# GpSimd's subtractions for the low parts of context and A, issued as three, three and two instructions each

## The chip, the cores and the metric

One Trainium2 chip, one of its cores. The metric is the device time of one execution in microseconds (us). Each time stands for whole executions of the program; the profile is of one further execution.

## What is computed

A cross-attention layer and a mixture-of-experts feed-forward layer behind it, both with a residual, all in float32. The change touches the attention alone:

```python
x   = x + xattn(layernorm(x), ctx)          # 32 batches, 56 queries, 1500 context rows, 16 heads
sim = (q k^T) / 8;  attn = softmax(sim);  out = attn v;  y = out Wo + bo
x   = x + ffn(layernorm(x))                 # 8 experts, the best 2 of each row, and a shared expert
```

## The kernel before

**The attention.** The kernel folds the projections of queries and keys into one matrix, so that a batch has a stationary operand A (128 x 896: 16 heads by 56 queries), which is multiplied with the transposed context ctxT (128 x 1500). A and the context are split into a high part, rounded to the format that TensorE multiplies fast, and a low part, which is the difference between the value and its high part. A product is then three matmuls: high by high, high by low, low by high (lines 700 to 702 for the scores, 721 to 723 for the values).

**Tiles and steps.** The 896 rows of a batch are 7 tiles of 128. Two batches make a pair, so a pair has 14 steps, n = 0 to 13, and there are 16 pairs. Pairs 0, 1 and 15 are written out, pairs 2 to 14 are a loop. Each engine has its own list of instructions in a fixed order; engines meet at semaphores alone. In step n TensorE makes the scores of tile n (lines 700 to 702), then a part of the value products of earlier tiles (lines 721 to 723), then it transposes the probabilities of tile n-1 (line 738, four transposes for each third). VectorE finds the maxima (line 1206) and subtracts for the low part of the transposed probabilities (line 1183). ScalarE makes the exponentials (line 1021) and the high parts of the probabilities (line 1035), and copies results out of the accumulator Ups into U (lines 1043 and 1044).

**GpSimd.** In each step it scales the probabilities of a tile, in thirds of 500 columns (line 634, here called the normalisation of the step), and TensorE's transposes wait for it third by third. Beside it GpSimd makes the splits for the batches, through two helpers: `round_hi` (line 457) and `rest_lo` (line 460), the subtraction. In the first batch of a pair they stand at these steps: ctxT's high part at n = 0 and its low part at n = 1, both for the next batch; A's both parts at n = 2, for the next batch; the context's high part at n = 3 and its low part at n = 4, for this batch. In the second batch they stand at n = 7, 8, 9, 10 and 11. In each step the split comes ahead of the normalisation. Some small work for the routing stands on GpSimd too: at n = 10 and 12 a Newton iteration (lines 518 and 520), at n = 12 two scatters ahead of it (line 545), at n = 13 a row normalisation behind the step's normalisation (line 526), for whose result TensorE waits with one transpose (line 771).

**What waits for the subtractions.** TensorE's scores wait for `ctxT_split` and `A_split` at the first tile of a batch; its value products wait for `ctx_split` at the first chunk of a batch, in steps 5 and 12. SyncE starts the next load into the one buffer `raw` when a subtraction has read it:

```python
rest_lo(ctxT_lo[u][:], raw[:, 0:M], ctxT_hi[u][:]).then_inc(ctxT_split, 1)
...
pool.wait_ge(ctxT_split, b + 2)
pool.sem_inc(raw_free, 1)
```

The first batch's A is subtracted ahead of all steps, as four instructions of 224 columns, one for each group of heads that ScalarE has copied.

Of the kernel before, what the change touches and what calls it, by code (L numbers as in the profile page):

```python
# [18 lines left out]
B, NQ, D, M = 32, 56, 128, 1500  # L19
SCALE = DH ** -0.5  # L20
EPS = 1e-5
ROWS = HEADS * NQ
TILES = ROWS // P
KP, KC = 125, 12
QUADS, CQ = 3, 4
THIRD = M // 3
# [50 lines left out]
def build_kernel(nc, x_tok, ctx, ctxT, wq, wk, wv, woT, bo, gate_wT, guT, dT, out):  # L77
    with ExitStack() as st:
        def sb(stack, name, shape, dt=F32):
            return stack.enter_context(nc.sbuf_tensor(name, shape, dt))  # L80
# [4 lines left out]
        def sem(name):  # L85
            return st.enter_context(nc.semaphore(name))
# [36 lines left out]
        ctxT_hi, ctxT_lo, ctx_hi, ctx_lo, A_hi, A_lo = ([None, None] for _ in range(6))  # L123


        with ExitStack() as early:
# [5 lines left out]
            raw = sb(early, "raw", [P, KC * D])  # L132
# [74 lines left out]
        ctxT_split, ctx_split, A_split = sem("ctxT_split"), sem("ctx_split"), sem("A_split")  # L207
# [55 lines left out]
        def first(k):  # L263
            return isinstance(k, int) and k == 0
# [4 lines left out]
        def no_next(k):  # L269
            return isinstance(k, int) and k >= PAIRS - 1  # L270
# [10 lines left out]
        def after_two(k):  # L281
            return not (isinstance(k, int) and k < 2)
# [166 lines left out]
        def _(pool):  # L449
            def held(sem, value):  # L450

                if not isinstance(value, int) or value > 0:
                    pool.wait_ge(sem, value)
                    pool.sem_inc(pool_held, 1)

            def round_hi(out, in_):
                nc.gpsimd.tensor_scalar(out, in_, 1.0, 1.0, ALU.mult, ALU.mult).then_inc(pool_hi, 1)

            def rest_lo(out, in_, hi):
                return nc.gpsimd.tensor_tensor(out, in_, hi.bitcast(F32), ALU.subtract)  # L460


            def split_T_hi(b, u, loads):
                pool.wait_ge(raw_loaded, 16 * loads)
                held(s_ready, 3 * TILES * (b - 1))
                round_hi(ctxT_hi[u][:], raw[:, 0:M])

            def split_T_lo(u, his):
                pool.wait_ge(pool_hi, his)
                rest_lo(ctxT_lo[u][:], raw[:, 0:M], ctxT_hi[u][:]).then_inc(ctxT_split, 1)  # L470

            def split_A(k, u, his):
                pool.wait_ge(A_copied, AEV * k + AEV)
                held(s_ready, 3 * TILES * (2 * k + u - 1))
                src = A_raw[:, u, :, :].rearrange("p h q -> p (h q)")
                round_hi(A_hi[u][:], src)
                pool.wait_ge(pool_hi, his)
                rest_lo(A_lo[u][:], src, A_hi[u][:]).then_inc(A_split, 1)

            nc.gpsimd.memset(eps[:], EPS).then_inc(eps_ready, 1)  # L480
            nc.gpsimd.memset(ident[:], 0.0).then_inc(ident_zero, 1)
# [15 lines left out]
                           allow_small_or_imprecise_dtypes=True).then_inc(tables_ready, 1)  # L497
            split_T_hi(0, 0, 1)
            split_T_lo(0, 1)
            pool.wait_ge(ctxT_split, 1)  # L500
            pool.sem_inc(raw_free, 1)
            for j in range(AEV):
                pool.wait_ge(A_copied, j + 1)
                heads = slice(j * HPE, j * HPE + HPE)
                rows = slice(j * HPE * NQ, (j + 1) * HPE * NQ)
# [3 lines left out]
            def residual(q):  # L509
                pool.wait_ge(res_loaded, 16 * q + 16)  # L510
                pool.wait_ge(loaded_rows, 32)
                nc.gpsimd.tensor_tensor(x_res[:], x_res[:], bo_rows[:], ALU.add).then_inc(res_ready, 1)

            def newton(q, n):

                if n == 0:
                    held(r_var_ready, q + 1)
                nc.gpsimd.tensor_scalar(r_term[:], r_rstd[:], r_rstd[:, 0:1], r_half[:, 0:1], ALU.mult, ALU.mult).then_inc(r_term_made, 1)
                held(r_term_made, NEWTON * q + n + 1)
                nc.gpsimd.tensor_scalar(r_rstd[:], r_term[:], 1.5, r_rstd[:, 0:1], ALU.add, ALU.mult).then_inc(r_rstd_ready, 1)  # L520
                held(r_rstd_ready, NEWTON * q + n + 1)

            def row_normalised(q):
                held(r_rstd_ready, NEWTON * q + NEWTON)
                held(xs_sent, 32 * q)
                nc.gpsimd.tensor_scalar(xw[:, 0, 0:D], x1_row[:], r_mv[:, 0:1], r_rstd[:, 0:1], ALU.subtract,
                                        ALU.mult).then_inc(x2_ready, 1)

            def second_row(q):

                held(x2_ready, q + 1)
                nc.gpsimd.tensor_copy(xw[:, 1, 0:D], xw[:, 0, 0:D]).then_inc(ids_copied, 1)
                nc.gpsimd.tensor_copy(xw[:, :, IDCOL:IDCOL + 1].bitcast(I32), ids[:, :, bass.ds(q, 1)]).then_inc(ids_copied, 1)

            def keep(q):
                held(x2T_copied, q + 1)
                nc.gpsimd.tensor_copy(xnT[:, slot(q)], x2T[:]).then_inc(x2T_kept, 1)

            def scatter(q):
                pool.wait_ge(xs_cleared, 32 * (TQ + 1))  # L540
                pool.wait_ge(ids_copied, 2 * q + 2)
                pool.wait_ge(weights_ready, q + 1)
                held(slots_ready, q + 1)
                for c in range(2):
                    pool.indirect_dma_start(out=xs_dram, out_offset=bass.IndirectOffsetOnAxis(ap=slot_at[:, c:c + 1], axis=0),
                                            in_=xw[:, c, :], in_offset=None).then_inc(xs_sent, 16)
# [39 lines left out]
            def step(k, n):  # L586
                u, i = n // TILES, n % TILES
                b, nu = 2 * k + u, 1 - u
                if n == 12 and after_two(k):
                    scatter(k - 2)  # L590
                if n == 5 and not first(k):
                    residual(k - 1)
                if n == 0 and after_two(k):
                    second_row(k - 2)
                if n == 1 and after_two(k):
                    keep(k - 2)
                if n == 13 and not first(k):
                    if isinstance(k, int) and k == 1:
                        pool.wait_ge(tables_ready, 6)
                    row_normalised(k - 1)  # L600
                if no_next(k) and n == 5:
                    table_constants()
                last_batch = no_next(k) and u == 1
                his = 3 * b + 1 if not last_batch else 3 * b - 1
                loads = 2 * b + 1 if not last_batch else 2 * b
                if not last_batch:
                    if i == 0:
                        split_T_hi(b + 1, nu, loads + 1)
                    if i == 1:
                        split_T_lo(nu, his + 1)  # L610
                        pool.wait_ge(ctxT_split, b + 2)
                        pool.sem_inc(raw_free, 1)
                    if i == 2:
                        split_A(k + u, nu, his + 2)
                if i == 3:
                    pool.wait_ge(raw_loaded, 16 * (loads + 2))
                    held(pv_done, 2 * b - 2)
                    round_hi(ctx_hi[u][:], raw[0:KP, :].rearrange("p (c d) -> p c d", c=KC))
                if i == 4:
                    pool.wait_ge(pool_hi, his + 3)  # L620
                    rest_lo(ctx_lo[u][:], raw[0:KP, :].rearrange("p (c d) -> p c d", c=KC), ctx_hi[u][:]).then_inc(ctx_split, 1)
                    pool.wait_ge(ctx_split, b + 1)
                    pool.sem_inc(raw_free, 1)
                if n == 10 and not first(k):
                    newton(k - 1, 0)
                    newton(k - 1, 1)
                if n == 12 and not first(k):
                    newton(k - 1, 2)
                g = k * STEPS + n
                held(rec_done, g + 1)  # L630
                pr = probs[n % 2]
                for t in range(3):
                    c = slice(t * THIRD, t * THIRD + THIRD)
                    nc.gpsimd.tensor_scalar(pr[:, c], pr[:, c], rec_sum[:, n % 2:n % 2 + 1], 1.0, ALU.mult, ALU.mult).then_inc(norm_done, 1)  # L634
# [25 lines left out]
            for r in range(SL):  # L660
                if r == SCATTER_AT:
                    scatter(PAIRS - 1)
                for c in X2_AT.get(r, ()):
# [6 lines left out]
                    in_=y_sb[r % YB][:], in_offset=None).then_inc(y_sent[r % YB], 16)  # L670
            for g in (0, 3, 1):
                t0, n = GROUPS[g]
                t = slice(t0, t0 + n)
# [8 lines left out]
            t = slice(t0, t0 + n)  # L682
# [270 lines left out]
        def _(act):  # L953
# [108 lines left out]
            def x2_round(n):  # L1062
                act.wait_ge(x2T_kept, EARLY_PAIRS)
                act.wait_ge(A_made, AEV * PAIRS)
                hi, _, x = span(n)
                nc.scalar.activation(hi, x, ACT.Copy).then_inc(x2_rounded, 1)
# [625 lines left out]
```

## Time and profile before

| what | value |
|---|---|
| median of 3 runs | 1504.05 us (1502.41 to 1504.2) |
| the profiled execution, its own time | 1504.64 us |
| its span, first to last instruction | 1502.8 us |
| mean granted TensorE clock | 0.996 |
| busy: TensorE / its weight loads | 1480.0 us / 1334.6 us |
| busy: VectorE / GpSimd / ScalarE | 1122.5 us / 1020.9 us / 959.1 us |

Busy times are unions of the instructions' spans. Matmuls are pipelined and their ends are modelled, so a span that is all busy is not TensorE at its peak. The time of an execution lies 1.84 us above its span here.

### The profile page before, as it was taken

Reading aid. Unit: us, or ns where it says so; the run is one execution under the profiler, and the core shown is the slowest. Engines: PE = TensorE matmul, PEld = TensorE weight load, DVE = VectorE, ACT = ScalarE, POOL = GpSimd, SP = SyncE. Lnnn points to the kernel's source line nnn. Section 1 sums busy time; section 2 is a strip of 40 time slices with the busy share of each in tenths; the row PEclk is TensorE's granted clock in tenths of the full one; section 3 lists DMA queues with packets and bytes.
Section 4 is the critical chain, followed back from the end, with each engine's and each line's share of the span. In section 5 each row is a group of like instructions: output and inputs, shape, how many; then the busy total and the mean of one; then the engine's idle time right before and its main releaser. Section 6 shows DMA issues by size and latency. Waiting matters only on the chain.

```text
span 1502.8 us, 31417 instructions
## 1 busy us (share of the span) xinstructions
PE 1480.0 (98%) x8994; PEld 1334.6 (89%) x8994; DVE 1122.5 (75%) x2770; ACT 959.1 (64%) x2414; POOL 1020.9 (68%) x1172
## 2 busy tenths in 40 slices
PE   8999999999999999999999999999999999999998
PEld 6889999898989899898989999898989999888898
DVE  6777777778687777878687777778687777776677
ACT  4666666666566675666566665656666666757665
POOL 4666676758676766758576776758576776747664
PEclk9999999999999999999999999999999999999999
DMA  8555110111011110111011110111011110105122
GB/s 157 95 98 99 58 42 25 45 44 32 33 47 41 47 41 23 44 44 36 29 46 41 47 41 23 44 44 40 28 43 41 47 41 27 42 25 167 47 61 97
DMA packets 62290, 77.79 MB, mean 52 GB/s; under 512 B 19424, under 2 KB 50384, under 8 KB 62240
## 3 DMA queue, kind: packets, MB, share of 16 engines
q1 hardware_dynamic: 60096, 73.01, 17.1%
q0 software_dynamic: 2144, 4.16, 0.9%
q8 instruction: 26, 0.43, 0.1%
q14 instruction: 24, 0.20, 0.0%
HBM read 63.24 MB, written 13.91 MB: 51 GB/s over the span
## 4 chain that ended last, share of the span: by engine, by line
PE 94%; POOL 1%; DMA 1%; DVE 1%; issue 1%; ACT 1%; SPq 0%; POOLq 0%; ACTq 0%; DVEq 0%
PE turned L738 19%; PE Ups L721 10%; PE Ups L723 10%; PE S L700 10%; PE Ups L722 10%; PE S L701 10%; PE S L702 10%; PE misc L765 4%; PE misc L753 4%; PE Ups L901 1%; PE turned L880 1%; PE S L870 1%; PE S L872 1%; PE S L871 1%; POOL probs L634 1%
## 5 line engine op out<-in xcount | busy, mean ns | idle before, releaser
L1021 ACT ACTIVATE probs<-S,small 128x500 f32<-128x500 f32 x672 | 449.9, 673 | 433.8 <-DVE small L1210 433.8
L634 POOL TENSOR_SCALAR probs<-probs,small 128x500 f32<-128x500 f32 x672 | 447.8, 683 | 369.9 <-DVE small L1195 352.2
L1183 DVE TENSOR_TENSOR pT_lo<-turned,pT_hi 125x512 fp32r<-125x512 f32 x672 | 450.7, 684 | 202.2 <-ACT pT_hi L1035 201.4
L1206 DVE TENSOR_REDUCE small<-S 128x1 f32<-128x500 f32 x672 | 450.7, 677 | 108.2 <-PE S L702 105.9
L1035 ACT ACTIVATE pT_hi<-turned 125x512 fp32r<-125x512 f32 x672 | 376.7, 601 | 44.1 <-PE turned L738 40.3
L738 PEld LDWEIGHTS turned<-ident,probs 128*125 128x125 f32 x2688 | 327.9, 187 | 15.9 <-POOL probs L634 3.0
L738 PE MATMUL turned<-ident,probs 128*125 128x128 f32 x2688 | 332.7, 273 | 3.4 <-DVE pT_lo L1183 2.3
L721 PE MATMUL Ups<-pT_hi,ctx_hi 125*128 125x512 f32 (+1 forms) x768 | 283.4, 369 | 1.8 <-issue 0.9
L700 PE MATMUL S<-ctxT_hi,A_hi 128*128 128x500 f32 x672 | 279.6, 416 | 2.2 <-POOL A_lo L460 1.8
L723 PE MATMUL Ups<-pT_hi,ctx_lo 125*128 125x512 f32 (+1 forms) x768 | 280.7, 366 | 0.0
L722 PE MATMUL Ups<-pT_lo,ctx_hi 125*128 125x512 f32 (+1 forms) x768 | 278.5, 363 | 0.0
L702 PE MATMUL S<-ctxT_hi,A_lo 128*128 128x500 f32 x672 | 261.5, 389 | 0.0
L701 PE MATMUL S<-ctxT_lo,A_hi 128*128 128x500 f32 x672 | 261.3, 389 | 0.0
L721 PEld LDWEIGHTS Ups<-pT_hi,ctx_hi 125*128 125x128 f32 x768 | 144.2, 188 | 27.1 <-issue 8.9
L722 PEld LDWEIGHTS Ups<-pT_lo,ctx_hi 125*128 125x128 f32 x768 | 145.0, 189 | 19.0
L723 PEld LDWEIGHTS Ups<-pT_hi,ctx_lo 125*128 125x128 f32 x768 | 144.0, 188 | 17.3
L702 PEld LDWEIGHTS S<-ctxT_hi,A_lo 128*128 128x128 f32 x672 | 126.6, 188 | 25.1
L700 PEld LDWEIGHTS S<-ctxT_hi,A_hi 128*128 128x128 f32 x672 | 127.3, 189 | 20.7 <-issue 2.6
L701 PEld LDWEIGHTS S<-ctxT_lo,A_hi 128*128 128x128 f32 x672 | 127.7, 190 | 17.3
L1021 ACT ACTIVATION_READ_ACCUMULATOR probs<-S,small 128x1 f32 x672 | 133.0, 198 | 0.0
L460 POOL TENSOR_TENSOR ctx_lo<-raw,ctx_hi 125x1536 fp32r<-125x1536 f32 x32 | 111.4, 3482 | 0.0
L460 POOL TENSOR_TENSOR ctxT_lo<-raw,ctxT_hi 128x1500 fp32r<-128x1500 f32 x32 | 109.4, 3418 | 0.1
(226 smaller groups left out, 1518.9 us busy)
## 6 DMA issues: line engine op xcount, KB each, us to landing
raw<-ctxT SPq DMA_DIRECT2D x32, 750.0 KB
raw<-ctx SPq DMA_DIRECT2D x32, 750.0 KB
x_by_rank<-template SPq DMA_DIRECT2D x14, 516.0 KB, 8.5
gu_raw<-guT SPq DMA_DIRECT2D x9, 352.0 KB, 5.8
xs<-x_by_rank SPq DMA_DIRECT2D x35, 65.0 KB, 1.9
d_raw<-dT SPq DMA_DIRECT2D x9, 192.0 KB, 5.8
y_back<-y_by_choice SPq DMA_DIRECT2D x6, 256.0 KB, 3.5
x_res<-x_tok SPq DMA_DIRECT2D x16, 56.0 KB, 7.0
```

Source lines behind the costliest of these rows:

```text
L634: nc.gpsimd.tensor_scalar(pr[:, c], pr[:, c], rec_sum[:, n % 2:n % 2 + 1], 1.0, ALU.mult, ALU.mult).then_inc(norm_done, 1)
L700: nc.tensor.matmul(out, A_hi[u][:, r], ctxT_hi[u][:, c], start=True, stop=False)
L701: nc.tensor.matmul(out, A_hi[u][:, r], ctxT_lo[u][:, c], start=False, stop=False)
L702: nc.tensor.matmul(out, A_lo[u][:, r], ctxT_hi[u][:, c], start=False, stop=True).then_inc(s_ready, 1)
L721: nc.tensor.matmul(out, ctx_hi[u][:, c, :], pT_hi[half][:, c, :], start=(c == 0), stop=False)
L722: nc.tensor.matmul(out, ctx_hi[u][:, c, :], pT_lo[half][:, c, :], start=False, stop=False)
L723: mm = nc.tensor.matmul(out, ctx_lo[u][:, c, :], pT_hi[half][:, c, :], start=False, stop=(c == KC - 1))
L738: mm = nc.tensor.transpose(turned[q][0:KP, j, :], probs[(n - 1) % 2][:, c:c + KP], ident[:])
L1021: nc.scalar.activation(probs[n % 2][:, t * THIRD:t * THIRD + THIRD], S[:, t, 0:THIRD], ACT.Exp, bias=neg_max[:, n % 2:n % 2 + 1], accum_ou ...
L1035: nc.scalar.activation(pT_hi[half][:, q * CQ:q * CQ + CQ, place * P:place * P + P], turned[q][0:KP, :, :], ACT.Copy).then_inc(hi_done, 1)
L1183: nc.vector.tensor_tensor(pT_lo[half][:, c, r], turned[q][0:KP, :, :], pT_hi[half][:, c, r].bitcast(F32), ALU.subtract).then_inc(lo_done, 1)
L1206: nc.vector.tensor_reduce(part_max[:, t:t + 1], S[:, t, 0:THIRD], AX.X, ALU.max).then_inc(pmax_done, 1)
```

## The change

Every low part is still made by the same subtraction of the same numbers on GpSimd. `split_T_lo` makes ctxT's in three instructions of 500 columns, `split_A` A's in two of 448, and the step makes the context's in three of 512. The semaphore is raised by the last of them alone. The first batch's four subtractions for A stay as they are.

```diff
+            def rest_parts(out, in_, hi, parts):
+
+                for p in parts:
+                    ins = rest_lo(out(p), in_(p), hi(p))
+                return ins
...
             def split_T_lo(u, his):
                 pool.wait_ge(pool_hi, his)
-                rest_lo(ctxT_lo[u][:], raw[:, 0:M], ctxT_hi[u][:]).then_inc(ctxT_split, 1)
+                thirds = [slice(t * THIRD, t * THIRD + THIRD) for t in range(3)]
+                rest_parts(lambda c: ctxT_lo[u][:, c], lambda c: raw[:, c], lambda c: ctxT_hi[u][:, c], thirds).then_inc(ctxT_split, 1)
...
                 pool.wait_ge(pool_hi, his)
-                rest_lo(A_lo[u][:], src, A_hi[u][:]).then_inc(A_split, 1)
+                halves = [slice(0, ROWS // 2), slice(ROWS // 2, ROWS)]
+                rest_parts(lambda c: A_lo[u][:, c], lambda c: src[:, c], lambda c: A_hi[u][:, c], halves).then_inc(A_split, 1)
...
                 if i == 4:
                     pool.wait_ge(pool_hi, his + 3)
-                    rest_lo(ctx_lo[u][:], raw[0:KP, :].rearrange("p (c d) -> p c d", c=KC), ctx_hi[u][:]).then_inc(ctx_split, 1)
+                    rows = raw[0:KP, :].rearrange("p (c d) -> p c d", c=KC)
+                    quads = [slice(c * CQ, c * CQ + CQ) for c in range(QUADS)]
+                    rest_parts(lambda c: ctx_lo[u][:, c, :], lambda c: rows[:, c, :], lambda c: ctx_hi[u][:, c, :], quads).then_inc(ctx_split, 1)
```

On GpSimd in steps 1 and 2 of a pair of the loop, the order before the change reads as follows (`probs` is the normalisation; ISA and REGISTER_ALU rows are waits and their counting):

```order
L460 TENSOR_TENSOR ctxT_lo<-raw,ctxT_hi 128x1500
L611 REGISTER_ALU
L453 REGISTER_ALU
L634 TENSOR_SCALAR probs<-probs,small 128x500 x3
L473 ISA
L457 TENSOR_SCALAR A_hi<-A_raw 128x896
L477 REGISTER_ALU
L460 TENSOR_TENSOR A_lo<-A_raw,A_hi 128x896
```

The same place with the change, where the lines behind the helper have moved down by 6 to 10:

```order
L460 TENSOR_TENSOR ctxT_lo<-raw,ctxT_hi 128x500 x3
L619 REGISTER_ALU
L453 REGISTER_ALU
L644 TENSOR_SCALAR probs<-probs,small 128x500 x3
L480 ISA
L457 TENSOR_SCALAR A_hi<-A_raw 128x896
L484 REGISTER_ALU
L460 TENSOR_TENSOR A_lo<-A_raw,A_hi 128x448 x2
```

Nothing has changed places and no wait has come between the parts. On GpSimd in steps 11 to 13 of the last pair, before the change:

```order
L460 TENSOR_TENSOR ctx_lo<-raw,ctx_hi 125x1536
L634 TENSOR_SCALAR probs<-probs,small 128x500 x3
L545 DMA x_by_rank<-xw,slot_at 15232x130 x2
L518 TENSOR_SCALAR r_term<-r_rstd,r_half 112x1
L520 TENSOR_SCALAR r_rstd<-r_term,r_rstd 112x1
L634 TENSOR_SCALAR probs<-probs,small 128x500 x3
L526 TENSOR_SCALAR xw<-x_row,r_mv,r_rstd 112x128
```

And with the change:

```order
L460 TENSOR_TENSOR ctx_lo<-raw,ctx_hi 125x512 x3
L644 TENSOR_SCALAR probs<-probs,small 128x500 x3
L553 DMA x_by_rank<-xw,slot_at 15232x130 x2
L526 TENSOR_SCALAR r_term<-r_rstd,r_half 112x1
L528 TENSOR_SCALAR r_rstd<-r_term,r_rstd 112x1
L644 TENSOR_SCALAR probs<-probs,small 128x500 x3
L534 TENSOR_SCALAR xw<-x_row,r_mv,r_rstd 112x128
```

Here too only the subtraction's row is another; the normalisations, the scatters, the Newton step and the row normalisation follow it in the old order. The lists of the other engines hold the same rows as before.

## Rows read from the trace of the kernel before

**Rows 1.** The page: busy time, share of the span, instructions

```profile
PE 1480.0 (98%) x8994; PEld 1334.6 (89%) x8994; DVE 1122.5 (75%) x2770; ACT 959.1 (64%) x2414; POOL 1020.9 (68%) x1172
```

**Rows 2.** Windows, steady stretch: length, busy (count) of PE, PEld, DVE, ACT, POOL; clock; DMA

```profile
280.00:1340.00 1060.00, 1059.25 (x6405) 954.88 (x6404) 803.77 (x1957) 684.57 (x1738) 737.35 (x843) 1.00 0.11 39
```

**Rows 3.** The page: the chain that ended last, by engine

```profile
PE 94%; POOL 1%; DMA 1%; DVE 1%; issue 1%; ACT 1%; SPq 0%; POOLq 0%; ACTq 0%; DVEq 0%
```

**Rows 4.** Waits of TensorE: us in total, times, longest

```profile
PE turned L738 <- DVE pT_lo L1183: 2.3, 2, 1.2
PE S L700 <- POOL A_lo L460: 1.8, 1, 1.8
...
PE misc L771 <- POOL xw L526: 1.1, 1, 1.1
PE turned L738 <- POOL probs L634: 1.1, 1, 1.1
```

**Rows 5.** Lines by form, GpSimd: count, busy us, mean ns, idle before

```profile
L460 POOL TENSOR_TENSOR ctxT_lo<-raw,ctxT_hi 128x1500 fp32r<-128x1500 f32 x32 | 109.4, 3418 | 0.1
L460 POOL TENSOR_TENSOR A_lo<-A_raw,A_hi 128x896 fp32r<-128x896 f32 x31 | 65.2, 2104 | 2.6
...
L457 POOL TENSOR_SCALAR ctxT_hi<-raw 128x1500 fp32r<-128x1500 f32 x32 | 46.3, 1446 | 14.4 <-DMA raw<-ctxT 14.4
```

**Rows 6.** Timeline of GpSimd at the start: start us, us, instruction, [idle before]

```profile
16.47 3.36 POOL L460 TENSOR_TENSOR ctxT_lo<-raw,ctxT_hi 128x1500 fp32r<-128x1500 f32 x1
20.00 1.91 POOL L460 TENSOR_TENSOR A_lo<-A_raw,A_hi 128x224 fp32r<-128x224 f32 x3 [0.18 <-POOL ctxT_lo L460]
22.27 0.75 POOL L460 TENSOR_TENSOR A_lo<-A_raw,A_hi 128x224 fp32r<-128x224 f32 x1 [0.36 <-ACT A_raw L958]
```

**Rows 7.** Timeline of GpSimd, normalisations of steps 1 to 4, one pair

```profile
708.84 1.99 POOL L634 TENSOR_SCALAR probs<-probs,small 128x500 f32<-128x500 f32 x3 [0.36 <-POOL ctxT_lo L460]
...
713.97 2.00 POOL L634 TENSOR_SCALAR probs<-probs,small 128x500 f32<-128x500 f32 x3
...
719.41 2.00 POOL L634 TENSOR_SCALAR probs<-probs,small 128x500 f32<-128x500 f32 x3 [0.94 <-DVE small L1195]
...
725.75 2.00 POOL L634 TENSOR_SCALAR probs<-probs,small 128x500 f32<-128x500 f32 x3 [0.91 <-DVE small L1195]
```

**Rows 8.** Timeline of TensorE: transposes of steps 1 and 2, same pair

```profile
711.48 1.47 PE L738 MATMUL turned<-ident,probs 128*125 128x128 f32 x12
...
716.92 1.48 PE L738 MATMUL turned<-ident,probs 128*125 128x128 f32 x12
```

**Rows 9.** Timeline of GpSimd, steps 9 to 13 of the same pair

```profile
759.08 2.00 POOL L634 TENSOR_SCALAR probs<-probs,small 128x500 f32<-128x500 f32 x3 [0.37 <-DVE small L1195]
...
766.90 3.48 POOL L460 TENSOR_TENSOR ctx_lo<-raw,ctx_hi 125x1536 fp32r<-125x1536 f32 x1
...
776.42 2.00 POOL L634 TENSOR_SCALAR probs<-probs,small 128x500 f32<-128x500 f32 x3 [0.37 <-POOL r_rstd L520]
778.41 0.79 POOL L526 TENSOR_SCALAR xw<-x_row,r_mv,r_rstd 112x128 f32<-112x128 f32 x1
781.55 2.00 POOL L634 TENSOR_SCALAR probs<-probs,small 128x500 f32<-128x500 f32 x3 [2.35 <-DVE small L1195]
```

**Rows 10.** Timeline of ScalarE and TensorE, steps 12 and 13, same pair

```profile
770.73 0.48 ACT L1044 ACTIVATE U<-Ups 128x336 f32<-128x336 f32 x1
...
771.47 0.49 PE L721 MATMUL Ups<-pT_hi,ctx_hi 125*128 125x512 f32 x1
...
779.07 1.47 PE L738 MATMUL turned<-ident,probs 128*125 128x128 f32 x12
780.38 0.26 PE L771 MATMUL misc<-ident,xw 112*128 112x112 f32 x1
```

**Rows 11.** Timeline of GpSimd, step 12 of pair 2, its first scatter

```profile
267.83 1.19 POOL L545 DMA_INDIRECT x_by_rank<-xw,slot_at  x1 [3.18 <-issue]
...
271.50 2.00 POOL L634 TENSOR_SCALAR probs<-probs,small 128x500 f32<-128x500 f32 x3 [0.37 <-POOL r_rstd L520]
```

**Rows 12.** Timeline of GpSimd, step 13 of the last pair

```profile
1366.76 0.80 POOL L526 TENSOR_SCALAR xw<-x_row,r_mv,r_rstd 112x128 f32<-112x128 f32 x1 [2.13 <-DMA x_by_rank<-xw,slot_at]
```

**Rows 13.** VectorE's line 1183: count, duration ns min/median/max, first and last start

```profile
L1183 DVE TENSOR_TENSOR pT_lo<-turned,pT_hi x672: 669/681/694, 35.9 to 1372.3; 125x512 fp32r<-125x512 f32 x168
```

## The prediction, made before the changed kernel had run

> **What bounds the kernel now.** I read the busy times first, then the stretch of the loop, the chain, and TensorE's waits. TensorE is busy for 98% of the span and GpSimd for 68% [rows 1]. In the 1060 us between 280 and 1340 us TensorE lacks 0.75 us of being busy all the time [rows 2], and the chain of work that ended last is TensorE for 94% and GpSimd for 1% [rows 3]. So in the loop TensorE's own list sets the pace. All that TensorE waited for GpSimd in the whole run is three stalls, 1.8 + 1.1 + 1.1 = 4.0 us [rows 4]: one at the start, one in pair 2, one in the last pair. The change can matter in two ways only: it lengthens those three stalls, or it makes GpSimd so late in a step of the loop that a new stall comes.
>
> **What an added instruction costs.** The change adds two instructions for each of 32 subtractions of ctxT and 32 of the context, and one for each of 31 of A: 64 + 64 + 31 = 159. The nearest rows are the first batch's subtractions for A, the same operation of the same line in pieces of 224 columns: three in 1.91 us, 0.637 us each [rows 6]. Four would be 2.55 us, where one of 896 columns takes 2.10 us [rows 5]. Three added instructions cost 0.45 us, 0.15 us each. Bounds: below, nothing, if a piece's fixed part hid behind its neighbour; less than nothing is excluded, since the piece of 224 costs 2.84 ns a column and the whole of 896 2.35 ns. Above, two rows. The normalisation takes 2.00 us for three pieces of 500 [rows 7], and the rounding of 1500 in one piece 1.45 us [rows 5]: (2.00 - 1.45)/2 = 0.28 us. And if a piece had to wait for its predecessor as the normalisation of step 1 waits for the subtraction ahead of it, idle for 0.36 us [rows 7], it would cost 0.15 + 0.36 = 0.51 us. I take 0.15, the row of the same operation. A subtraction of ctxT or of the context then ends 0.30 us later and one of A 0.15 us, in all 159 x 0.15 = 24 us more of GpSimd's time, on an engine with over 480 us idle.
>
> **Where that lies beside other work in the loop.** I go through a pair's steps and ask how late GpSimd may be. Step 1: ctxT's subtraction is followed by the normalisation, complete at 708.84 + 1.99 = 710.83, and its transposes start at 711.48 [rows 7, 8]: 0.65 us of cover even for the last third, whose transposes come last; needed 0.30. Step 2: A's subtraction adds 0.15 to that, the normalisation is complete at 715.97 and the transposes start at 716.92 [rows 7, 8]: 0.95 us against 0.45. Step 3: the load of the context starts when ctxT has been subtracted, so it lands up to 0.30 us later and the rounding moves with it, but the normalisation behind it idles 0.94 us for VectorE anyway, and step 4's behind the context's subtraction 0.91 us [rows 7]. So the lateness is gone twice in the first batch. Step 9: 0.37 us of idle time for VectorE against 0.15 [rows 9]. Step 11 is the tight one: the context's subtraction ends at 766.90 + 3.48 = 770.38 [rows 9], and the value products that need it start at 771.47 behind ScalarE's copy, which ends at 770.73 + 0.48 = 771.21 [rows 10]. Until then a delay of the subtraction costs nothing: 0.83 us against 0.30. All of GpSimd's work from there to step 13 stands back to back, so it moves by 0.30 us: the normalisation of step 12 is complete at 778.42 against transposes at 779.07, 0.65 us; the row normalisation ends at 779.20 against its transpose at 780.38, 1.18 us [rows 9, 10]. The normalisation of step 13 then idles 2.35 us for VectorE [rows 9], which ends it. What it would cost without that cover: the subtraction's lateness beyond 0.83 us, once in each of 16 pairs.
>
> A rule from the Trainium skill speaks for more. Its "Perfetto Trace Analysis", section "Optimizing Scalar/DVE Operations", says that where such an engine isn't saturated but causes bubbles on others, breaking up its instructions may let work be completed sooner. By the trace the bubbles are 4.0 us in all [rows 4], and by the rule the sum would be at best 1504.64 - 4.0 = 1500.6 us, by the rows a little over 1504.64. The rule needs a consumer that can start on the first piece; here the diff raises the semaphore with the last piece alone.
>
> **Where nothing covers it.** Start: ctxT's first subtraction is followed by three quarters of A, and the fourth idles 0.36 us for ScalarE [rows 6]; 0.30 fits: 0 (at 0.28 a piece 0.56 - 0.36 = 0.20, at 0.51 0.66). Pair 2: the first scatter takes 3.18 us longer to issue than others, the normalisation starts at 271.50, and TensorE waits for it [rows 11, 4]. The context's subtraction stands ahead in the same unbroken row: +0.30 (0 if the scatter waits for something at a fixed time). Last pair: the row normalisation waits for the scatters' landing [rows 12], and the scatters stand behind the context's subtraction; TensorE waits 1.1 us for it [rows 4]: +0.30. Sum on the profiled execution's own time: 1504.64 + 0 + 0.30 + 0.30 = 1505.24 us. That execution lies 0.59 us above the median of 1504.05, so against the median the forecast is 1504.65, no change that can be measured. About 0.2%, 3.0 us, is what a measurement of this kernel can tell.
>
> **Rivals.** *A: each piece waits until its predecessor is complete.* At 0.51 us a piece the context's subtraction of step 11 ends 1.02 us later, 0.19 us beyond its cover, in 16 pairs 3.0 us; the three exposed places give 0.66 + 1.02 + 1.02 = 2.7 us; in all 1504.05 + 5.7 = 1509.8. For it: that idle time of 0.36 us is real [rows 7], and no row shows pieces of this size in the loop. Against: three quarters of A follow each other at 0.637 us, without room for such a wait [rows 6]. It passes 3.0 us from 0.44 us a piece on, where the three places give 0.52 + 0.88 + 0.88 = 2.3 us and the loop 16 x 0.05 = 0.8 us.
>
> *B: VectorE gets through sooner.* VectorE may be held up by a long instruction of GpSimd, and shorter ones would let it in between. Against: its 672 subtractions for the probabilities take 669 to 694 ns, whatever GpSimd does beside them [rows 13], where a wait of up to 3.4 us would stand out. And TensorE waited for them 2.3 us in the whole run [rows 4], so the gain is at most that: 1504.65 - 2.3 = 1502.3, within 0.2%. The Trainium skill's "SBUF — State Buffer", section "SBUF: two separate sides", has such a lock, held for a whole instruction, between GpSimd and a VectorE instruction with two inputs there; line 1183 has one input in PSUM, and by this rule of the Trainium skill it would go free, which agrees with its durations.
>
> *C: the breaking up releases TensorE's three stalls.* 1504.05 - 4.0 = 1500.0. Against: no semaphore is raised sooner. It would take an effect that no row shows.
>
> **How the numbers follow.** The forecast has 0.85: 1504.65 us; its own range goes from 1504.05 (nothing a piece) to 1505.4 (0.28 a piece: 0.20 + 0.56 + 0.56 = 1.3), and by the spread of the runs shown, 1.6 us down, from 1502.4. A has 0.09, B 0.02, C 0.04. Leaving out C and the far end of A, and taking in B, the range is 1502.2 to 1507.4, where the upper end is A at 0.44 us a piece, 1504.05 + 3.1 = 1507.1, and 0.3 us of spread. Within 0.2% holds the forecast and B: 0.87; slower is A: 0.09; faster is C: 0.04.
>
> **What the profile after would show.** Right: the line of `rest_lo` with pieces of 500, 512 and 448 columns at about 1.24, 1.26 and 1.13 us (the whole's time and 0.15 us a piece, divided), 24 us more GpSimd time, TensorE busy for all but a microsecond of the loop, and no new kind of TensorE wait for GpSimd. The normalisations of steps 3, 4, 8 and 13 idle shorter for VectorE, by up to 0.3 us. The stalls in pair 2 and in the last pair are about 0.3 us longer. Wrong: pieces that start with a gap between them (A), a wait of line 721 on the context's low part in each pair, or matmuls that go at another pace while GpSimd works, which I have no row for.

## The result, and the profile after

The changed kernel takes 1499.28 us (median of 6 runs, 1496.02 to 1500.43), the kernel before 1504.18 us in the same session (6 runs, 1502.41 to 1505.5). The ratio is 0.9963 with a 95% interval from 0.9953 to 0.9974: faster by 4.9 us, 0.37%. The prediction was no measurable change, 1504.65 us, and its range ended at 1502.2, so it foresaw neither that there is a gain nor its size. The profiled execution of the changed kernel took 1499.04 us, with a span of 1497.1 us.

The page's busy times, in the form of [rows 1]:

```profile
PE 1476.4 (99%) x8994; PEld 1332.7 (89%) x8994; DVE 1121.7 (75%) x2770; ACT 959.0 (64%) x2414; POOL 1043.3 (70%) x1331
```

GpSimd works 22.4 us longer in 159 more instructions (the prediction had 24 us), and the kernel is faster all the same. So the gain isn't GpSimd's own work becoming shorter. The pieces cost what was said: the subtraction's line in the changed kernel, with count, duration in ns (least, median, most) and first and last start, answers to [rows 5].

```profile
L460 POOL TENSOR_TENSOR ctxT_lo<-raw,ctxT_hi x96: 1236/1266/1337, 16.4 to 1292.2; 128x500 fp32r<-128x500 f32 x96
L460 POOL TENSOR_TENSOR ctx_lo<-raw,ctx_hi x96: 1258/1283/1316, 48.5 to 1350.6; 125x512 fp32r<-125x512 f32 x96
L460 POOL TENSOR_TENSOR A_lo<-A_raw,A_hi x66: 646/1144/1164, 20.3 to 1297.9; 128x448 fp32r<-128x448 f32 x62, 128x224 fp32r<-128x224 f32 x4
```

Predicted were 1.24, 1.26 and 1.13 us. The loop kept its pace too. Its steady stretch, with the columns of [rows 2]:

```profile
280.00:1335.00 1055.00, 1054.25 (x6378) 951.18 (x6377) 799.47 (x1948) 681.41 (x1731) 751.76 (x964) 1.00 0.11 39
```

TensorE lacks 0.75 us there, as before. At any point of the loop the two traces differ by a constant: the transposes at 711.48 [rows 8] stand at 706.58 now, and the value product at 771.47 [rows 10] at 766.57, both 4.90 us earlier. So what was gained was gained ahead of the loop's steady rounds. TensorE's waits, in the form of [rows 4] (total, times, longest), say which two:

```profile
PE S L710 <- POOL A_lo L460: 1.8, 1, 1.8
...
PE turned L748 <- DVE pT_lo L1193: 1.2, 1, 1.2
PE misc L781 <- POOL xw L534: 1.0, 1, 1.0
```

The start's stall is as long as before and the last pair's 0.1 us shorter. One of the two stalls for VectorE's `pT_lo` has gone (2.3 us in two, now 1.2 in one), and the stall for `probs` in pair 2 has gone whole (1.1 us).

**The first place: pair 0, at 39 us.** This is VectorE's timeline of the kernel before around it (start us, us, instruction):

```profile
32.36 3.47 DVE L1220 CAST tri_r<-tri 112x112 fp32r<-112x112 f32 x1
35.75 0.20 DVE L1221 CAST ones_r<-ones 112x112 fp32r<-112x112 f32 x1
```

Two casts of the same size: one takes 0.20 us, the other 3.47. Here is what GpSimd does meanwhile in the kernel before:

```profile
32.35 3.40 POOL L460 TENSOR_TENSOR ctxT_lo<-raw,ctxT_hi 128x1500 fp32r<-128x1500 f32 x1
```

The cast starts and ends with the subtraction. In the changed kernel VectorE's timeline has these rows:

```profile
32.77 1.21 DVE L1230 CAST tri_r<-tri 112x112 fp32r<-112x112 f32 x1
33.90 1.29 DVE L1231 CAST ones_r<-ones 112x112 fp32r<-112x112 f32 x1
```

and GpSimd's this one, its three thirds taken together:

```profile
32.66 3.68 POOL L460 TENSOR_TENSOR ctxT_lo<-raw,ctxT_hi 128x500 fp32r<-128x500 f32 x3
```

Each cast now lasts as long as one third. Two casts take 2.42 us instead of 3.59, and VectorE is 1.2 us further. The Trainium skill's "SBUF — State Buffer", section "SBUF: two separate sides", has GpSimd's lock on a shared port held for a whole instruction against VectorE's operations in a fast mode that uses two ports; that the casts end with GpSimd's pieces agrees with it (3.47 us with the whole, 1.21 and 1.29 with thirds). Whether the casts ran in such a mode, no row shows. Behind the casts in VectorE's list stand the maxima of the next tile and the `pT_lo` of the last, and TensorE's transposes wait for `pT_lo`. In the kernel before, TensorE reads:

```profile
39.49 1.82 PE L738 MATMUL turned<-ident,probs 128*125 128x128 f32 x8 [1.04 <-DVE pT_lo L1183]
40.97 0.77 PE L700 MATMUL S<-ctxT_hi,A_hi 128*128 128x500 f32 x1
41.53 0.62 PE L701 MATMUL S<-ctxT_lo,A_hi 128*128 128x500 f32 x1
```

and in the changed kernel, for the same instructions:

```profile
38.05 1.95 PE L748 MATMUL turned<-ident,probs 128*125 128x128 f32 x12
39.76 0.47 PE L710 MATMUL S<-ctxT_hi,A_hi 128*128 128x500 f32 x1
40.07 0.39 PE L711 MATMUL S<-ctxT_lo,A_hi 128*128 128x500 f32 x1
```

From the first transpose to the next tile's scores it takes 3.21 us before (37.76 to 40.97) and 1.71 now. The score matmuls after the stall are slow in this trace of before (0.62 us where 0.39 is usual): the stretch from 39 to 44 us, with the columns of [rows 2], has a granted clock of 0.66 there,

```profile
39.00:44.00 5.00, 4.50 (x17) 3.87 (x17) 3.00 (x7) 3.88 (x10) 4.92 (x6) 0.66 0.38 123
```

where the engine had sat idle for 1.04 us just ahead and part of the stretch ran at the lower level of 1.2 GHz; with the change it is 1.00:

```profile
39.00:44.00 5.00, 4.87 (x31) 3.97 (x30) 4.08 (x10) 4.04 (x11) 4.78 (x6) 1.00 0.48 140
```

That slow stretch costs another 0.8 us (the nine score matmuls with their gap: 40.97 to 44.18, now 39.76 to 42.17). A drop at this place isn't in every profile in which a cast is held for the whole subtraction (e2_pad32 has it, e3_pad128 and e8_no_ctxT_pieces haven't), so of pair 0's 2.2 us some is chance of this one profile.

**The second place: pair 2, at 268 us.** The scatter of [rows 11] had 3.18 us of "issue" ahead of it ("issue" is time in which an engine waits for nothing that the profile shows). In the changed kernel GpSimd's timeline reads:

```profile
260.76 2.00 POOL L644 TENSOR_SCALAR probs<-probs,small 128x500 f32<-128x500 f32 x3 [0.36 <-POOL ctx_lo L460]
262.93 1.19 POOL L553 DMA_INDIRECT x_by_rank<-xw,slot_at  x1 [0.18 <-issue]
...
266.61 2.00 POOL L644 TENSOR_SCALAR probs<-probs,small 128x500 f32<-128x500 f32 x3 [0.37 <-POOL r_rstd L528]
```

3.00 us of the wait have gone. Among GpSimd's waits (total, times, longest) the scatters' line stood so before,

```profile
POOL x_by_rank L545 <- issue: 10.4, 31, 3.2
```

and stands so now:

```profile
POOL x_by_rank L553 <- issue: 7.5, 31, 0.3
```

One wait of 31 was long, and the other 30 have 0.24 us on average. TensorE ran 2.70 us less late at the next tile: 1.11 us of stall, and the rest in transposes that came in pieces and in the row normalisation's transpose behind them. The scatter's code waits for semaphores, but the profile shows none that ended this wait; VectorE's cast of `slot_at`, the one that it names at another scatter, was complete at 258.2 us. The DMA view has something else. For 264.6 to 267.9 us, inside the wait of the kernel before, it lists by queue the packets, the MB and the share of 16 engines:

```profile
q1 hardware_dynamic: 100, 0.50, 37.1%
q14 instruction: 1, 0.01, 0.6%
```

Queue 14 brings instructions; the page of the changed kernel has 25 packets for the whole run (24 before), of more than one engine, as e2_pad32 shows below:

```profile
q14 instruction: 25, 0.20, 0.0%
```

0.20 MB in 25 packets is 8 KB each. One such packet lands at 265.8 us in the kernel before, while GpSimd stands still, and none in the 8 us ahead. In the changed kernel it lands at 249.7 us, while GpSimd has a row of work before it. So the reading is: GpSimd had run to the end of the instructions it held, and stood until the next block came. The change puts 32 instructions ahead of that scatter (2 in the first ctxT, 10 each in pairs 0, 1 and 2), so the block ends elsewhere. In later rounds of the loop no such packet comes between about 266 and 1280 us and no such wait, which fits a loop whose body is fetched once.

Together: 2.2 us in pair 0, 2.7 us in pair 2, and 0.8 us in the tail, where the traces differ in which stretches had the lower clock and in one wait for a load (1.4 us before, 2.1 now); the tails of all ten profiles lie up to 2.8 us apart, so 0.8 us there may be chance. That makes 5.7 us between the two spans, 4.9 us between the medians.

### The profile page after: what moved, and what is told of

Same layout as the page of the kernel before. It is cut to its first block, busy times and chain, and to the rows that moved or that the text cites. A ratio compares the mean times of both kernels' runs of the same rounds, so it can differ in the third digit from the quotient of the medians.

```text
span 1497.1 us, 31576 instructions
## 1 busy us (share of the span) xinstructions
PE 1476.4 (99%) x8994; PEld 1332.7 (89%) x8994; DVE 1121.7 (75%) x2770; ACT 959.0 (64%) x2414; POOL 1043.3 (70%) x1331
## 4 chain that ended last, share of the span: by engine, by line
PE 94%; DMA 1%; POOL 1%; DVE 1%; issue 1%; ACT 1%; SPq 1%; POOLq 0%; ACTq 0%; DVEq 0%
PE turned L748 19%; PE Ups L731 11%; PE Ups L733 10%; PE Ups L732 10%; PE S L710 10%; PE S L711 10%; PE S L712 10%; PE misc L775 4%; PE misc L763 4%; PE Ups L911 1%; PE turned L890 1%; PE S L880 1%; PE S L881 1%; PE S L882 1%; DMA raw<-ctxT 1%
## 5 line engine op out<-in xcount | busy, mean ns | idle before, releaser
L712 PE MATMUL S<-ctxT_hi,A_lo 128*128 128x500 f32 x672 | 261.7, 389 | 0.0
L460 POOL TENSOR_TENSOR ctx_lo<-raw,ctx_hi 125x512 fp32r<-125x512 f32 x96 | 120.5, 1286 | 0.0
L460 POOL TENSOR_TENSOR ctxT_lo<-raw,ctxT_hi 128x500 fp32r<-128x500 f32 x96 | 118.7, 1264 | 0.1
```

What stands on the lines that cost most here:

```text
L712: nc.tensor.matmul(out, A_lo[u][:, r], ctxT_hi[u][:, c], start=False, stop=True).then_inc(s_ready, 1)
```

## The experiments

Two theories were left to tell apart after the traces. The one: the gain is two side effects, VectorE's casts that are held for a shorter time and a block of instructions that ends elsewhere. The rival: the pieces themselves help, since GpSimd's work in smaller pieces lets others through or lets a consumer start sooner, all along the kernel. In the expectations, "the change" is the kernel after. The kernel before had a median of 1504.41 us (30 runs) beside the first four and 1504.07 us (23 runs) beside the last four.

**The casts moved, nothing split (e1_casts_early).**

```diff
+            dve.wait_ge(tables_ready, 6)
+            nc.vector.tensor_copy(tri_r[:], tri[:]).then_inc(tri_rounded, 1)
+            nc.vector.tensor_copy(ones_r[:], ones[:]).then_inc(tri_rounded, 1)
             dve.wait_ge(loaded_x0, 16)
...
-                if first(k) and n == 1:
-                    dve.wait_ge(tables_ready, 6)
-                    nc.vector.tensor_copy(tri_r[:], tri[:]).then_inc(tri_rounded, 1)
-                    nc.vector.tensor_copy(ones_r[:], ones[:]).then_inc(tri_rounded, 1)
```

> The kernel before, with VectorE's two casts (tri_r, ones_r) moved from step 1 of pair 0 to the head of VectorE's list, where GpSimd is idle. No subtraction is split. Theory of the held cast (the 3.47 us cast waits for the whole subtraction of ctxT beside it): pair 0 gets 2 to 2.6 us shorter, the stall of 3.18 us at the first scatter of pair 2 stays; about 1501.9 us. Rival, the pieces themselves help somewhere: no change, 1504.2 us.

Measured: 1501.86 us (11 runs), ratio 0.9981 [0.9972, 0.999], 2.55 us less. VectorE's timeline of this kernel:

```profile
3.01 0.22 DVE L1160 CAST tri_r<-tri 112x112 fp32r<-112x112 f32 x1 [3.01 <-POOL carry L496]
3.15 0.21 DVE L1161 CAST ones_r<-ones 112x112 fp32r<-112x112 f32 x1
```

Both casts take what one of them took before, and of TensorE's 2.3 us of waits for `pT_lo` one of 0.5 us is left. The wait in pair 2 stays, as its scatter on GpSimd shows:

```profile
263.88 1.19 POOL L545 DMA_INDIRECT x_by_rank<-xw,slot_at  x1 [2.84 <-issue]
```

So the casts alone are worth about half of the gain, with no subtraction split.

**32 instructions that do nothing, nothing split (e2_pad32).**

```diff
+        idle = sb(st, "idle", [P, 128], mybir.dt.uint8)
...
+            for j in range(32):
+                nc.gpsimd.memset(idle[:, j:j + 1], 0)
             split_T_hi(0, 0, 1)
```

> The kernel before, with 32 tiny memsets of an unused tile added to GpSimd's list in its idle time ahead of the first subtraction: as many instructions as the change adds ahead of the first scatter of pair 2. No subtraction is split. Theory of the instruction block (the 3.18 us are a wait for GpSimd's next instructions, and 32 more ahead move the place where a block ends): the stall at the first scatter goes, 2.7 us, pair 0 stays as it was; about 1501.5 us. Rival, the pieces themselves shorten the stall: it stays, 1504.2 us.

Measured: 1500.89 us (11 runs), ratio 0.9973 [0.9964, 0.9981], 3.52 us less than before. The scatter of pair 2 on GpSimd:

```profile
264.52 1.19 POOL L548 DMA_INDIRECT x_by_rank<-xw,slot_at  x1 [0.17 <-issue]
```

The packet lands at 250.0 us here, and TensorE gets 2.73 us earlier through pair 2. Of the twelve instruction packets between 20 and 266 us, three come earlier than in the kernel before (68.4 is now 33.1, 190.1 is 169.2, 265.8 is 250.0), and the nine others stay within 0.5 us. Only GpSimd's list has changed, so these three are GpSimd's. A cast is still held (VectorE reached the first ahead of the subtraction, so they took 0.42 and 3.46 us), both stalls for `pT_lo` are as they were (2.2 us), and the clock drops at 39 us here too (0.66 from 39 to 44 us). A kernel with 32 instructions more and nothing else is faster: the place in the instruction stream decides, not what the instructions do.

**128 of them (e3_pad128).** The edit is shown against the experiment before.

```diff
-            for j in range(32):
+            for j in range(128):
```

> As the one before, with 128 memsets: 8192 bytes if an instruction has 64 (the size of a packet of the instruction queue that lands inside the stall). Theory of the instruction block: the blocks end at the same places of the loop as before, so the stall of about 3.2 us stands at the first scatter of pair 2 again; 1504.2 us. If any shift cures it: the stall is gone as with 32, about 1501.5 us.

Measured: 1503.96 us (12 runs), ratio 0.9997 [0.9984, 1.0009], no gain. The scatter again, and the instruction queue between 264.6 and 268.2 us:

```profile
268.13 1.19 POOL L548 DMA_INDIRECT x_by_rank<-xw,slot_at  x1 [2.98 <-issue]
```

```profile
q14 instruction: 1, 0.01, 0.5%
```

With 128 more the wait is back, and one packet more has come at the start (at 5.0 us). So the ends of blocks lie a whole fraction of 128 instructions apart: 32 move the end, 128 move it onto the same place, which leaves 64 or 128. The Trainium skill's "Runtime: NRT & Kernel Launch", section "Instruction fetch mechanics", has instructions come in blocks, with the cost of crossing one mostly hidden. That agrees with the packet at 249.7 us of the changed kernel, behind which no wait is seen, and not with the one here, with 2.98 us in the open (3.18 in the kernel before). The packets measured are of 8 KB where the page of the Trainium skill has 16 KiB for a block; the measurement decides.

**Both, nothing split (e4_casts_pad32).**

```diff
+            dve.wait_ge(tables_ready, 6)
+            nc.vector.tensor_copy(tri_r[:], tri[:]).then_inc(tri_rounded, 1)
+            nc.vector.tensor_copy(ones_r[:], ones[:]).then_inc(tri_rounded, 1)
             dve.wait_ge(loaded_x0, 16)
...
+            for j in range(32):
+                nc.gpsimd.memset(idle[:, j:j + 1], 0)
             split_T_hi(0, 0, 1)
```

(The tile `idle` and the four lines taken out are as in the first two experiments.)

> The casts moved and 32 memsets added, no subtraction split. The two theories together: both gains, 1504.2 - 2.3 - 2.7 = 1499.2 us, at or a little below the changed kernel, since GpSimd saves the 22 us of the pieces but nobody waits for them. Rival, that the pieces are needed: clearly above the changed kernel's 1499.3 us.

Measured: 1498.71 us (6 runs), ratio 0.9961 [0.9948, 0.9974], 5.70 us less; the sum of the two apart is 2.55 + 3.52 = 6.07 us. Its scatter:

```profile
261.06 1.19 POOL L548 DMA_INDIRECT x_by_rank<-xw,slot_at  x1 [0.16 <-issue]
```

Without one split subtraction this kernel is as fast as the changed one (0.9963 [0.9953, 0.9974]; the intervals lie on each other). That decides against the rival: if the pieces helped all along the kernel, this one would have to lack that help. Its casts took 1.10 and 1.03 us at the head of the list, not 0.22 and 0.21 as in the first experiment: the 32 memsets run beside them, one behind the other, from 2.92 to 4.04 us, and the casts end at 4.11 and 4.18. So many short instructions in a row can hold a cast too; nobody waited for it there.

**The changed kernel with 96 more, 128 in all (e5_after_pad96).**

```diff
+            for j in range(96):
+                nc.gpsimd.memset(idle[:, j:j + 1], 0)
             split_T_hi(0, 0, 1)
```

(The tile `idle` is added as before.)

> The changed kernel with 96 tiny memsets of an unused tile ahead of GpSimd's first subtraction: with the change's own 32 that is 128 instructions ahead of the first scatter. All subtractions are in pieces. Theory of the instruction block: the stall of about 3 us at the first scatter of pair 2 is back although the pieces are there, pair 0's gain stays; 1499.3 + 2.7 = about 1502.0 us. Rival, the pieces cure the stall: no stall, 1499.3 us.

Measured: 1501.72 us (11 runs), ratio 0.999 [0.9979, 1.0], so by the medians 2.55 of the 4.9 us are given back, by the ratios (0.999 against 0.9963) about 4. The wait is back too:

```profile
265.17 1.19 POOL L556 DMA_INDIRECT x_by_rank<-xw,slot_at  x1 [2.95 <-issue]
```

Its packet lands at 263.1 us. TensorE's stall for `probs` in pair 2 is back as well, with 1.2 us.

**One subtraction alone, in six parts (e6_one_in_six).** The kernel before, where only ctxT's subtraction in step 1 of pair 0 is split.

```diff
-                rest_lo(ctxT_lo[u][:], raw[:, 0:M], ctxT_hi[u][:]).then_inc(ctxT_split, 1)
+                n = 6 if isinstance(his, int) and his == 2 else 1
+                for c in (slice(t * M // n, (t + 1) * M // n) for t in range(n)):
+                    ins = rest_lo(ctxT_lo[u][:, c], raw[:, c], ctxT_hi[u][:, c])
+                ins.then_inc(ctxT_split, 1)
```

> The kernel before with one subtraction alone in pieces: that of ctxT in step 1 of pair 0, in six of 250 columns. Theory of the held cast: a cast waits for the one piece that runs beside it, so the two casts take about 0.7 us each (before 3.47 and 0.20, with thirds 1.21 and 1.29); pair 0 gets about 2 us shorter; a stall of about 3 us stays at or a few instructions ahead of the first scatter of pair 2; about 1501.9 us. Rival, the casts are held by something else: they keep their 3.5 us in all, 1504.2 us.

Measured: 1500.33 us (7 runs), ratio 0.9969 [0.9958, 0.998], 3.74 us less, more than any theory had for it. The casts did what was expected:

```profile
33.47 0.70 DVE L1223 CAST tri_r<-tri 112x112 fp32r<-112x112 f32 x1
34.09 0.75 DVE L1224 CAST ones_r<-ones 112x112 fp32r<-112x112 f32 x1
```

The hold goes with the length of GpSimd's instruction: 3.47, 1.21 and 0.70 us for the whole, a third and a sixth. What missed is pair 2, where a wait of about 3 us was to stay. GpSimd's timeline:

```profile
261.25 2.00 POOL L637 TENSOR_SCALAR probs<-probs,small 128x500 f32<-128x500 f32 x3 [0.66 <-POOL ctx_lo L460]
...
264.06 1.19 POOL L548 DMA_INDIRECT x_by_rank<-xw,slot_at  x1 [0.81 <-issue]
```

Five instructions more are enough: the packet comes at 261.7 us, while the normalisation of 2.00 us runs, so part of the fetch is hidden behind it, and 0.81 + (0.66 - 0.36) = 1.1 us are left in the open. TensorE gained 2.09 us in pair 2, which fits a time below the expected one. How few instructions would do wasn't tried.

**The changed kernel with the casts moved as well (e7_after_casts_early).**

```diff
+            dve.wait_ge(tables_ready, 6)
+            nc.vector.tensor_copy(tri_r[:], tri[:]).then_inc(tri_rounded, 1)
+            nc.vector.tensor_copy(ones_r[:], ones[:]).then_inc(tri_rounded, 1)
             dve.wait_ge(loaded_x0, 16)
```

(The four lines of step 1 are taken out as in the first experiment.)

> The changed kernel with VectorE's two casts moved to the head of its list. Theory of the held cast: thirds still leave 2.4 us in the casts where 0.3 would do, so pair 0 gains a little more, 1 to 1.5 us; about 1498.2 us, the same as the kernel with casts moved and 32 memsets. Rival, thirds have already given all: 1499.3 us.

Measured: 1499.41 us (5 runs, 1496.78 to 1503.05), ratio 0.9964 [0.995, 0.9977]. It shows no further gain, and is inconclusive: in the profiled run, the slowest of the five, the first load came 3 us later, so that GpSimd's first rounding had

```profile
18.03 1.44 POOL L457 TENSOR_SCALAR ctxT_hi<-raw 128x1500 fp32r<-128x1500 f32 x1 [15.05 <-DMA raw<-ctxT]
```

and TensorE's stall at the start was 5.0 us where the other profiles have 1.7 to 3.3. The casts took 0.22 and 0.21 us.

**The changed kernel with ctxT whole (e8_no_ctxT_pieces).**

```diff
-                thirds = [slice(t * THIRD, t * THIRD + THIRD) for t in range(3)]
-                rest_parts(lambda c: ctxT_lo[u][:, c], lambda c: raw[:, c], lambda c: ctxT_hi[u][:, c], thirds).then_inc(ctxT_split, 1)
+                rest_lo(ctxT_lo[u][:], raw[:, 0:M], ctxT_hi[u][:]).then_inc(ctxT_split, 1)
```

> The changed kernel with ctxT's subtractions whole again (A and the context stay in pieces): 18 instructions more than before ahead of the first scatter, and the whole subtraction of ctxT beside the casts. Theory of the two causes: pair 0 loses its gain (casts 3.7 us in all), the block ends 18 instructions ahead of the scatter, where GpSimd has work queued, so the stall is gone or hidden; about 1501.5 us. If pair 0's gain came from other pieces: 1499.3 us.

Measured: 1501.08 us (11 runs), ratio 0.9984 [0.9975, 0.9994]: 1.9 us of the gain are given back by the medians (4.90 less 2.99), 3 by the ratios. VectorE's cast is held again:

```profile
32.67 2.96 DVE L1229 CAST tri_r<-tri 112x112 fp32r<-112x112 f32 x1
```

and the scatter, 18 instructions behind its old place, is not (0.18 us of issue). The clock didn't drop at 39 us in this profile, and TensorE came through pair 0 only 0.6 us later than in the changed kernel's. The medians carry the verdict here, the one profile doesn't.

The kernel with the casts early and the block's end moved is the best version found; that it beats the changed kernel isn't shown.

## Why the prediction was wrong, point by point

- **The step that failed:** "The change can matter in two ways only: it lengthens those three stalls, or it makes GpSimd so late in a step of the loop that a new stall comes." It left out two ways. Work of another engine can be held while a GpSimd instruction lasts (the casts), and instructions added anywhere ahead move the place at which an engine runs out of instructions. By the medians the runs put 2 to 4 us on each: the casts 2.55 us where they alone were moved and 1.9 us where they are held again in the changed kernel, the block's end 3.52 and 2.55 us in the same way.
- **"Pair 2: +0.30".** It went the other way by 2.70 us in the profiled runs. The 3.18 us "issue" of [rows 11] was taken as a property of the scatter that moves with the work ahead of it. By the padded kernels it was a wait for instructions. GpSimd's waits had the sign: one of 31 was long, the others 0.24 us on average, so it was no property of the instruction. The text gave the other case a bracket, "0 if the scatter waits for something at a fixed time", and no rival.
- **"Last pair: +0.30".** TensorE's stall is 1.0 us, not 1.4. Measured against the loop's shift of 4.90 us, the last normalisation of step 12 starts 0.28 us later (1356.84 before, 1352.22 now) but the row normalisation only as early as before:

```profile
1361.85 0.80 POOL L534 TENSOR_SCALAR xw<-x_row,r_mv,r_rstd 112x128 f32<-112x128 f32 x1 [1.97 <-DMA x_by_rank<-xw,slot_at]
```

  1366.76 - 4.90 = 1361.86 [rows 12]. The scatters' landing took the lateness up; that normalisation of before lasted 2.15 us where 2.01 stands now, which took up another part.
- **Rival B had the right mechanism at the wrong instruction, and a chance of 0.02.** "VectorE may be held up by a long instruction of GpSimd" was weighed against line 1183 alone [rows 13], whose 672 durations are indeed untouched. No other line of VectorE was asked. The casts stood at 3.47 and 0.20 us, and in the chain that ended last with 3.39 us:

```profile
32.44 3.39 DVE tri_r L1220
```

  Its price, at most 2.3 us, was the right order for the casts (2.55 us), but by luck: it was the sum of two stalls for `pT_lo`, of which one stayed in the changed kernel. It left out the clock behind the stall and, apart from it, pair 2.
- **Rival C's time, 1500.0, was near by chance; its mechanism wasn't.** It wanted the three stalls for GpSimd released. Two of the three are as long as before, within 0.1 us; the third fell for another reason. The breaking-up rule that the prediction took from the Trainium skill's "Perfetto Trace Analysis", section "Optimizing Scalar/DVE Operations", where it is stated of ScalarE and VectorE, would have named the sign, but the kernel that splits nothing (1498.71 us) shows that the bubbles didn't close by work completed sooner.
- **What held.** An added piece costs 0.14 to 0.15 us (thirds take 3.71 us for ctxT and 3.77 for the context on average, where the whole took 3.42 and 3.48), so rival A had no ground. The lateness is covered in the loop, where it was said: in the changed kernel the normalisations idle 0.69, 0.63 and 0.20 us in steps 3, 4 and 9 (0.94, 0.91 and 0.37 before [rows 7, 9]), and step 13's 2.07 (2.35). GpSimd's timeline of the changed kernel in steps 1 and 11, in the same pair:

```profile
700.16 3.71 POOL L460 TENSOR_TENSOR ctxT_lo<-raw,ctxT_hi 128x500 fp32r<-128x500 f32 x3
704.23 2.00 POOL L644 TENSOR_SCALAR probs<-probs,small 128x500 f32<-128x500 f32 x3 [0.36 <-POOL ctxT_lo L460]
...
761.99 3.77 POOL L460 TENSOR_TENSOR ctx_lo<-raw,ctx_hi 125x512 fp32r<-125x512 f32 x3
766.13 1.99 POOL L644 TENSOR_SCALAR probs<-probs,small 128x500 f32<-128x500 f32 x3 [0.36 <-POOL ctx_lo L460]
```

  Step 1's normalisation is complete at 706.23 and TensorE's transposes start at 706.58: 0.35 us of cover left, 0.65 less 0.30. In step 11 the subtraction ends at 765.76 against value products at 766.57, 0.81 us left. The start cost nothing, as said.

Two things stay open. Why the wait in pair 2 is as long as it is: the load of the next ctxT fills the DMA engines at that time (queue 1 holds 37.1% of them in the rows above), and no run took that load away. But the packet's own record ends at 266.1 us and the scatter starts at 267.83, and e1, e3 and e5 have 1.7 to 1.8 us at the same place, so more than half of the wait lies behind the packet, and no row says what fills it.

And how pair 0's share divides between the held casts and the clock. The traces bound it. From the first score matmul of step 2 to that of step 9 in pair 0 (33.88 to 77.17 us in the kernel before), TensorE takes 40.5 to 40.9 us in the six profiles with the casts moved or the subtraction beside them in pieces. It takes 41.35 and 41.68 us in the two with a cast held whole and no drop of the clock (e8, e3), and 43.29 and 43.66 us in the two with a cast held whole and the drop (before, e2). So the hold alone costs 0.5 to 1.2 us, and with the drop it is 2.4 to 3.2 us. The drop came in two of four profiles with a whole hold and in none of six without it; that the hold brings it on isn't shown by so few.

## What to carry to other kernels

When a change adds or moves instructions, look at every engine beside it for an instruction that takes far longer than another of the same size, and ask what ran on the neighbour meanwhile; the chain that ended last names those that matter. An "issue" wait that one round of a loop has and the others have not may belong to the place in the instruction stream, as it did here: look for an instruction packet in it, and try a few idle instructions or a moved one before anything else. A gain of a few us at two places isn't evidence for the idea behind an edit until a kernel without the idea, but with the same side effects, has been timed.

## What the runs showed of the hardware that was not expected

- A cast of 112 x 112 on VectorE, 0.20 us alone, took 3.47 us beside one GpSimd subtraction of 128 x 1500, 1.21 us beside thirds and 0.70 us beside sixths of it: it ends when GpSimd's instruction ends. Beside 32 memsets in a row, 1.12 us in all, two such casts took 1.10 and 1.03 us. VectorE's 672 subtractions of line 1183, with one input in PSUM, show nothing of the kind.
- GpSimd stood for 3.18, 2.98 and 2.95 us at the same scatter with 0, 128 and 128 instructions more ahead of it, for 0.81 us with 5, and for 0.17, 0.18 and 0.18 us with 32, 32 and 18. No other "issue" wait of GpSimd in these kernels was longer than 0.3 us.
- A stall of TensorE of 1.04 us had a stretch at the lower clock level behind it (granted clock 0.66 from 39 to 44 us), which cost 0.8 us more in that run. Of the three other profiles with a cast held whole, e2 had the drop too (0.66), and e3 and e8 stayed at 1.00.
